# A gated recurrent layer and a routed two-layer block on eight cores: another queue order, folded layers from f16 parts, an attention bias as a column, five weights split on POOL

## The chip, the cores and the metric

The kernel runs on all 8 cores of one Trainium2 chip. Each core works on one half of one of the 4 sequences. The metric is the device time in microseconds of the slowest core, as the median of several runs; lower is better. One core has the engines TensorE (PE, with its weight loads as PEld), VectorE (DVE), ScalarE (ACT), GpSimd (POOL) and SyncE (SP), each with its own queue, and they meet only at semaphores. The four compute engines read and write SBUF, the local memory; matmuls end in PSUM, eight banks of 128 x 512 f32.

## What is computed

The reference, cut to its core (x is 4 x 1024 x 128, EXP is 512, the experts are 8 blocks of 256 tokens, each with its own weights):

```python
mod = silu(c) @ wmod                      # six rows of 128: shift, scale, gate, twice
h = layernorm(x) * (1 + ca) + sa
x_in   = silu(h @ W1 + b1)
x_skip = silu(h @ W2 + b2)
z = sigmoid(x_in @ Wz + bz);  a = 1 - z
b = z * (x_in @ Wh + bh)
s_t = a_t * s_(t-1) + b_t                 # along the sequence
x = x + ga * ((x_skip + s) @ Wo + bo)
h = layernorm(x) * (1 + cb) + sb
xa = (layernorm(h) * ln_g + ln_b) @ attn_w + attn_b + h
up = gelu(xa @ w1[e] + b1[e])
y  = up @ w2[e] + b2[e]
x = x + gb * gelu(y @ next_w + next_b)
```

## The kernel before

**Tiling.** A core takes 1024 token columns: 512 of the first half of its sequence (only their carried state is wanted; a core that owns the first half gets zeros there) and 512 of its own. Activations stand turned, features on the 128 partitions and tokens along the row, in J = 4 planes of 128 features for the 512-wide layers. The own 512 tokens are taken in three parts, PARTS: two tiles of 128 tokens, then one, then one; so there are four groups, group 0 with 512 columns and groups 1 to 3 with 256, 128 and 128.

**Products.** Where it matters, a weight w times 64 and an activation v are each split into an f16 high part and an f16 low part, and a product is three f16 matmuls, w_hi v_hi + w_lo v_hi + w_hi v_lo (product, L872, L873, L876). High parts are a copy to f16 (POOL at L300, ACT at L380 and L385), low parts are one DVE instruction with two inputs in SBUF, 64 w - w_hi (split_lo, L534). Other products are f32 matmuls. The second expert layer and the next layer have nothing nonlinear between them, so the kernel multiplies their weights ahead of use (fold, L1071, four f32 matmuls of 128 x 128 for each of two experts, copied out by ACT at L456) and applies the folded weight once (contract, L1085).

**Stages in PE's queue.** Matmuls on zeros (keep_busy, L881) while the first DMAs run; the modulation; transposes of the normalised tiles (L886); W1 for group 0 (high parts L895, then L902 and L905); the gate product of group 0 plane by plane (gate_front, L938 and L942), with two small products between its second and third plane; W1 and W2 for the own tokens; hidden_front, the Wh product of group 0, four output planes j of 12 matmuls of 512 columns, with mean_of_attention (L928) ahead of plane 2, and ahead of plane 3 a wait for s_wa_ready, that is for a DVE instruction (L785) which uses that mean; then gate and hidden planes, output blocks and the expert block of the parts in turn.

**DVE's queue around the change.** Low parts and statistics in the front; then wh_lo (L534), the gates of the residuals (L715 to L722), the gated Wo (L729), xg (L735, the residual with its bias), the attention bias (L740); then for group 0, plane by plane, driven (L599, b from PSUM and z) and scanned (L617, the scan), with L785 behind the first scan; then the low parts of up0 and up1, the two expert weights.

**POOL's queue around the change.** Reciprocal roots (L307), w1_hi and wz_hi (L300), two broadcasts (L333), and own_low (L313): xin_lo = xin - xin_hi for the own tokens, four instructions of 128 x 512 with two inputs in SBUF. gate_plane(1, 0) on PE waits for all four. ACT makes the xin_hi for it (L412), loads its sigmoid table and makes z and a of group 0 (L422, L424).

All orders are written out by hand in the queues. SP starts all loads in a fixed order; the last four are up0, dn0, up1 and dn1.

## Time and profile before

| | us |
|---|---|
| median of 3 runs (lowest to highest) | 82.35 (82.06 to 82.39) |
| the profiled execution's own time | 82.41 |
| span of its slowest core (core 1) | 80.9 |
| spans of all cores | 79.2 to 80.9 |
| busy on core 1: PE, PEld, DVE, ACT, POOL | 73.7, 51.3, 56.3, 46.4, 23.2 |
| share of the chain that ended last: PE, DMA, DVE, ACT | 82%, 8%, 2%, 1% |

How to read it: busy times are sums of the instructions' records, and matmuls overlap in a pipeline, so a matmul with 512 columns has a record of 0.38 us but starts 0.216 us after the one ahead of it; the distance of starts is what it costs. Between the span and the time of the run lie 1.5 us that no engine's record covers.

### The profile page before, as it was taken

The page shows a single profiled execution, that of the slowest core. Times are in us where ns is not written, and L with a number is a line of the kernel's source. Part 1 is how long each engine was busy: PE and PEld are TensorE (multiplying, and loading weights), DVE is VectorE, ACT ScalarE, POOL GpSimd, SP SyncE. Part 2 cuts the span into 40 slices and gives each one's busy share as a digit, 9 for nine tenths or more (in the row PEclk, how much of TensorE's full clock was granted, in tenths as well). Part 3 has the DMA queues.
Part 4 walks back from the last instruction along what each step waited for, and adds up shares of the span by engine and source line. Part 5 has one row for each costly group of instructions (what it writes and reads, how often), then busy time and mean ns, then how long its engine had stood idle before and what let it go on. Part 6 is the DMA issues. An engine that isn't in the chain of part 4 may idle for free.

```text
span 80.9 us, 2040 instructions; the slowest of 8 cores (79.2 to 80.9 us)
## 1 busy us (share of the span) xinstructions
PE 73.7 (91%) x602; PEld 51.3 (63%) x602; DVE 56.3 (70%) x159; ACT 46.4 (57%) x104; POOL 23.2 (29%) x41
## 2 busy tenths in 40 slices
PE   0999459999999999999999999999999999989950
PEld 0363324446464444454468898999999999669940
DVE  2077773979969987019999908998899998752330
ACT  3312226996330899999954740378357812884940
POOL 5015363950300000992000000335426602740000
PEclk9999999999999999999999999999999999999999
DMA  0747899987541000000000000000000000000022
GB/s 0 227 122 161 225 366 326 253 262 173 202 188 44 0 0 4 0 0 0 0 8 0 0 0 0 0 4 8 0 0 12 0 0 0 0 12 0 4 69 61
DMA packets 3035, 5.52 MB, mean 68 GB/s; under 512 B 336, under 2 KB 976, under 8 KB 3024
## 3 DMA queue, kind: packets, MB, share of 16 engines
q1 hardware_dynamic: 2880, 5.33, 22.7%
q8 instruction: 5, 0.08, 0.4%
q10 hardware_dynamic: 144, 0.07, 0.3%
q14 instruction: 6, 0.05, 0.2%
HBM read 5.13 MB, written 0.26 MB: 67 GB/s over the span
## 4 chain that ended last, share of the span: by engine, by line
PE 82%; DMA 8%; DVE 2%; issue 2%; ACT 1%; SPq 1%; POOL 1%; DVEq 0%; ACTq 0%; POOLq 0%
PE bank L872 15%; PE bank L873 15%; PE bank L876 15%; PE bank L938 9%; DMA w_raw<-w 8%; PE bank L1085 5%; PE bank L942 4%; PE bank L1071 2%; PE bank L1004 2%; PE bank L1032 2%; PE bank L1001 1%; PE bank L1057 1%; PE bank L905 1%; PE bank L1065 1%; PE bank L1058 1%
## 5 line engine op out<-in xcount | busy, mean ns | idle before, releaser
L876 PE MATMUL bank<-xin_lo,wh_hi 128*128 128x128 f16 (+2 forms) x64 | 15.9, 272 | 0.0
L872 PE MATMUL bank<-xin_hi,wh_hi 128*128 128x128 f16 (+2 forms) x64 | 15.9, 272 | 0.0
L873 PE MATMUL bank<-xin_hi,wh_lo 128*128 128x128 f16 (+2 forms) x64 | 15.9, 272 | 0.0
L599 DVE SCALAR_TENSOR_TENSOR bb<-bank,bh,z 128x128 f32<-128x128 f32 (+2 forms) x16 | 7.4, 465 | 6.2 <-ACT z L422 4.2
L307 POOL TENSOR_TENSOR rstd<-var_eps,minus_half 128x2 f32<-128x2 f32 (+1 forms) x10 | 6.6, 661 | 12.9 <-DVE var_eps L553 12.9
L422 ACT ACTIVATE z<-bank,lead_sb 128x128 f32<-128x128 f32 (+2 forms) x16 | 7.5, 472 | 4.3 <-PE bank L876 4.2
L872 PE MATMUL bank<-xin_hi,wz_hi 128*128 128x128 f16 (+1 forms) x48 | 9.8, 237 | 0.0
L876 PE MATMUL bank<-xin_lo,wz_hi 128*128 128x128 f16 (+1 forms) x48 | 9.8, 237 | 0.0
L873 PE MATMUL bank<-xin_hi,wz_lo 128*128 128x128 f16 (+1 forms) x48 | 9.8, 237 | 0.0
L319 POOL TENSOR_TENSOR s_lo<-wh_raw,s_hi 128x256 f16<-128x256 f32 (+1 forms) x7 | 4.4, 622 | 18.2 <-ACT s_hi L435 18.2
L313 POOL TENSOR_TENSOR xin_lo<-hs,xin_hi 128x512 f16<-128x512 f32 x4 | 4.5, 1158 | 11.6 <-ACT xin_hi L412 11.6
L881 PE MATMUL bank<-zeros 128*128 128x512 f16 x14 | 6.1, 581 | 1.9 <-DVE zeros L742 1.9
L876 PEld LDWEIGHTS bank<-xin_lo,wh_hi 128*128 128x128 f16 x64 | 6.3, 98 | 2.1
L424 ACT ACTIVATE a<-bank,minus_bz 128x128 f32<-128x128 f32 (+2 forms) x16 | 7.6, 473 | 0.0
L873 PEld LDWEIGHTS bank<-xin_hi,wh_lo 128*128 128x128 f16 x64 | 6.3, 98 | 2.0
L872 PEld LDWEIGHTS bank<-xin_hi,wh_hi 128*128 128x128 f16 x64 | 6.3, 98 | 2.0
L435 ACT ACTIVATE s_hi<-wh_raw 128x256 f16<-128x256 f32 (+1 forms) x8 | 2.9, 363 | 6.4 <-DVE wh_raw L625 6.4
L938 PE MATMUL bank<-xin_hi,wz_hi 128*128 128x512 f16 x16 | 6.1, 379 | 0.0
L938 PE MATMUL bank<-xin_hi,wz_lo 128*128 128x512 f16 x16 | 6.1, 379 | 0.0
L617 DVE TENSOR_TENSOR_SCAN hs<-a,bb 128x512 f32<-128x512 f32 x4 | 4.9, 1225 | 0.7 <-DVE bb L599 0.7
L625 DVE SCALAR_TENSOR_TENSOR wh_raw<-hs,skip 128x128 f32<-128x128 f32 (+1 forms) x12 | 4.8, 410 | 0.3 <-DVE hs L617 0.2
L389 ACT ACTIVATE xm_hi<-bank,shift,scale 128x256 f16<-128x256 f32 (+1 forms) x3 | 1.9, 635 | 5.4 <-PE bank L886 5.4
(140 smaller groups left out, 178.2 us busy)
## 6 DMA issues: line engine op xcount, KB each, us to landing
wz_raw<-wz SPq DMA_DIRECT2D x4, 256.0 KB, 7.3
wh_raw<-wh SPq DMA_DIRECT2D x2, 512.0 KB, 10.0
w_raw<-w SPq DMA_DIRECT2D x2, 256.0 KB, 6.6
up_raw<-up SPq DMA_DIRECT2D x2, 256.0 KB, 13.1
dn_raw<-dn SPq DMA_DIRECT2D x2, 256.0 KB, 12.9
mid_sb<-mid SPq DMA_DIRECT2D x1, 384.0 KB, 8.7
lead_sb<-lead SPq DMA_DIRECT2D x1, 271.5 KB, 3.3
lead_sb<-own SPq DMA_DIRECT2D x1, 256.0 KB, 7.0
```

Of the source, the lines that this page charges most:

```text
L307: nc.gpsimd.tensor_tensor(rstd[n][:, at], var_eps[n][:, at], minus_half[:, 0:len(tiles)], ALU.pow).then_inc(s_rstd[n], 1)
L313: nc.gpsimd.tensor_tensor(xin_lo[:, j, N:], xin_plane(1, j), xin_hi[:, j, N:], ALU.subtract).then_inc(s_xin_lo1, 1)
L422: nc.scalar.activation(z[:, j, at], gate_bank(grp, j), ACT.Sigmoid, scale=UNSCALE, bias=cols[:, C_BZ + j:C_BZ + j + 1]).then_inc(s_z, 1)
L424: nc.scalar.activation(a[:, j, at], gate_bank(grp, j), ACT.Sigmoid, scale=-UNSCALE, bias=minus_bz[:, j:j + 1]).then_inc(s_a, 1)
L599: nc.vector.scalar_tensor_tensor(out=bb[:, j, at], in0=hidden_bank(grp, j), scalar=bh64[:, j:j + 1], in1=z[:, j, at], op0=ALU.add, op1=ALU ...
L617: nc.vector.tensor_tensor_scan(hs[:, j, GROUPS[grp]], a[:, j, at], bb[:, j, at], state, ALU.mult, ALU.add).then_inc(s_scan, 1)
L625: nc.vector.scalar_tensor_tensor(out=out[:, j, part_cols(p)], in0=hs[:, j, GROUPS[p + 1]], scalar=UNSCALE, in1=skip[:, j, part_cols(p)], o ...
L872: nc.tensor.matmul(psum, w_hi[n][:, block, w_cols], v_hi, start=first, stop=False)
L873: nc.tensor.matmul(psum, w_lo[n][:, block, w_cols], v_hi, start=False, stop=False)
L876: return nc.tensor.matmul(psum, w_hi[n][:, block, w_cols], v_lo, start=False, stop=final)
L881: nc.tensor.matmul(psum[:], zeros[:, 0:P], zeros[:], start=True, stop=True)
L938: nc.tensor.matmul(bank[4 + j][:], w["wz"][:, i, plane(j)], xin_hi[:, i, 0:N], start=i == 0 and w is w_hi, stop=False)
```

## The change

It consists of these parts:

- **Five weights.** WHOLE loses wn, dn0 and dn1, so these too get f16 parts. POOL makes the high parts of up0, up1, wn, dn0 and dn1 (split_hi_whole), ahead of own_low and behind a wait for xm_lo of the own tokens. DVE makes the five low parts behind gate_residual1 and ahead of driven(0, 0). Before, ACT made the high and DVE the low parts of up0 and up1, both behind group 0.
- **Fold.** Each of the eight f32 matmuls becomes three f16 ones; ACT's copy out takes the factor 1/4096.
- **Attention bias.** It becomes one column that is added where the turned layout is read: ab_column is made by one DVE instruction of 128 x 1, attended_high adds it as ACT's bias, attended_low as a scalar. Gone are lb_wide (POOL), attention_bias (DVE) and the three additions `biased` (POOL); the product with the attention weight has one column instead of 128.
- **Front.** Both pairs of transposes stand ahead of the first W1 matmul; the f32 copy xm of the first 512 columns is made by ACT, not by DVE; the four matmuls with w1_lo all stand ahead of the wait for xm_lo.
- **Next layer's bias.** Its product and its DVE instruction move into group 0: the product behind mean_of_attention, the instruction behind the first scan; PE waits for it ahead of plane 3.
- **Order.** From group 1 on, the queues of PE, ACT and DVE are in another order, written out instruction by instruction; mixed_low(1, 1) moves from DVE to POOL; the statistics of the second part go tile by tile; the last contraction has its own bank (7 in place of 0).

The core of the diff:

```diff
-WHOLE = ("wa", "wn", "dn0", "dn1")
+WHOLE = ("wa",)
@@ block.gpsimd
+            def split_hi_whole(n):
+                pool.wait_ge(s_raw[n][0], 16)
+                nc.gpsimd.tensor_scalar(w_hi[n][:], raw[n][:], WSCALE, 1.0, ALU.mult, ALU.mult).then_inc(s_w_hi[n], 1)
...
             broadcast(silu_wide, silu_c[:], s_wide)
-            pool.wait_ge(s_lead_in, 16)
-            broadcast(lb_wide, cols[:, C_LB:C_LB + 1], s_lb_wide)
             rsqrt(1, 2, X_SETS[2])
             rsqrt(1, 3, X_SETS[3])
+            pool.wait_ge(s_xm_lo, 3)
+            for n in ("up0", "up1", "wn", "dn0", "dn1"):
+                split_hi_whole(n)
             own_low()
@@ block.scalar
             for k in range(2):
                 turned1_high(k)
+                turned1_full(k)
             front_planes()
...
-            gate_planes(0)
-            for n in ("up0", "up1"):
-                split_hi(n)
+            for j in range(J):
+                gate_value(0, j)
+                gate_rest(0, j)
@@ block.vector
-            turned1_full(0)
             turned1_low(0)
             split_lo("w1")
-            turned1_full(1)
             turned1_low(1)
...
-            nc.vector.tensor_copy(ab_part[:], bank[1][:, P:2 * P]).then_inc(s_ab, 1)
+            nc.vector.tensor_tensor(ab_column[:], bank[1][:, 0:1], cols[:, C_AB:C_AB + 1], ALU.add).then_inc(s_ab, 1)
...
             gate_rows()
             gate_residual1()
-            attention_bias()
+            for n in ("up0", "up1", "wn", "dn0", "dn1"):
+                split_lo(n)
             dve.wait_ge(s_bias, 2)
             driven(0, 0)
             scanned(0, 0)
+            next_bias_column()
             dve.wait_ge(s_wa_mean, 1)
             nc.vector.tensor_tensor(raw["wa"][:, 0], raw["wa"][:, 0], bank[3][:, 0:D], ALU.subtract).then_inc(s_wa_ready, 1)
             for j in range(1, J):
                 driven(0, j)
                 scanned(0, j)
-            for n in ("up0", "up1"):
-                split_lo(n)
             split_lo("wo", wo_gated)
@@ block.tensor
-                    if j == 0:
-                        pe.wait_ge(s_xm_lo, 2)
+                pe.wait_ge(s_xm_lo, 2)
+                for j in range(J):
                     nc.tensor.matmul(bank[j][:], w_hi["w1"][:, 0, plane(j)], xm_lo[:, at], start=False, stop=True
                                      ).then_inc(s_xin_psum, 1)
...
                     if j == 3:
+                        pe.wait_ge(s_next_bias, 1)
                         pe.wait_ge(s_wa_ready, 2)
...
-                    mm = nc.tensor.matmul(folded_bank[e][:, plane(j)], raw[f"dn{e}"][:, 0, plane(j)], raw["wn"][:, 0],
-                                          start=j == 0, stop=j == J - 1)
+                nc.tensor.matmul(at, w_hi[n][:, 0, plane(j)], w_hi["wn"][:, 0], start=j == 0, stop=False)
+                nc.tensor.matmul(at, w_lo[n][:, 0, plane(j)], w_hi["wn"][:, 0], start=False, stop=False)
+                mm = nc.tensor.matmul(at, w_hi[n][:, 0, plane(j)], w_lo["wn"][:, 0], start=False, stop=j == J - 1)
```

What it moves, first on PE at the start of the program, from the first transposes (ident, n) to the W1 matmuls for group 0 (w_hi and w_lo are the parts of w1). Before:

```order
L886 MATMUL bank<-ident,n 128x128 x2
L881 MATMUL bank<-zeros 128x512
L895 MATMUL bank<-xm_hi,w_hi 128x256 x4
L886 MATMUL bank<-ident,n 128x128 x2
L881 MATMUL bank<-zeros 128x512 x2
L895 MATMUL bank<-xm_hi,w_hi 128x256 x4
L902 MATMUL bank<-xm_hi,w_lo 128x512
L905 MATMUL bank<-xm_lo,w_hi 128x512
```

And now:

```order
L907 MATMUL bank<-ident,n 128x128 x2
L902 MATMUL bank<-zeros 128x512
L907 MATMUL bank<-ident,n 128x128 x2
L902 MATMUL bank<-zeros 128x512
L916 MATMUL bank<-xm_hi,w_hi 128x256 x4
L902 MATMUL bank<-zeros 128x512
L916 MATMUL bank<-xm_hi,w_hi 128x256 x4
L923 MATMUL bank<-xm_hi,w_lo 128x512 x4
L926 MATMUL bank<-xm_lo,w_hi 128x512 x4
```

The second transposes now stand ahead of the first matmul that needs w1, and the four matmuls with w1_lo ahead of the first one that needs xm_lo.

Second, on DVE, from the gated Wo to the second plane of group 0. Before:

```order
L729 TENSOR_TENSOR wo_raw<-wo_raw,gates 128x512
L732 TENSOR_TENSOR rows_sb<-rows_sb,gates 128x128
L735 TENSOR_TENSOR xg<-lead_sb,rows_sb 128x128 x4
L740 TENSOR_TENSOR rows_sb<-rows_sb,ab_part 128x128
L599 SCALAR_TENSOR_TENSOR bb<-bank,bh,z 128x512
L617 SCALAR_TENSOR_TENSOR hs<-a,bb 128x512
L785 TENSOR_TENSOR mid_sb<-mid_sb,bank 128x128
L599 SCALAR_TENSOR_TENSOR bb<-bank,bh,z 128x512
```

And now:

```order
L751 TENSOR_TENSOR wo_raw<-wo_raw,gates 128x512
L754 TENSOR_TENSOR bo_rows<-bo_rows,gates 128x128
L757 TENSOR_TENSOR xg<-lead_sb,bo_rows 128x128 x4
L563 SCALAR_TENSOR_TENSOR up_lo<-up_raw,up_hi 128x512 x2
L563 SCALAR_TENSOR_TENSOR wn_lo<-mid_sb,wn_hi 128x128
L563 SCALAR_TENSOR_TENSOR dn_lo<-dn_raw,dn_hi 128x512 x2
L634 SCALAR_TENSOR_TENSOR bb<-bank,bh,z 128x512
L652 SCALAR_TENSOR_TENSOR hs<-a,bb 128x512
L724 TENSOR_SCALAR next_bias<-bank,lead_sb 128x2
L802 TENSOR_TENSOR mid_sb<-mid_sb,bank 128x128
```

Five low parts with two inputs in SBUF stand between xg and the first `bb` (driven(0, 0)), and one small instruction ahead of the one that PE waits for (mid_sb is the attention weight).

Third, on POOL, from the broadcasts to own_low (xin_lo<-hs,xin_hi). Before:

```order
L333 TENSOR_SCALAR silu_wide<-ones,silu_c 128x128
L333 TENSOR_SCALAR lb_wide<-ones,lead_sb 128x128
L307 TENSOR_TENSOR rstd<-var_eps,minus_half 128x2 x2
L313 TENSOR_TENSOR xin_lo<-hs,xin_hi 128x512 x4
L319 TENSOR_TENSOR s_lo<-wh_raw,s_hi 128x256 x4
```

And now:

```order
L328 TENSOR_SCALAR silu_wide<-ones,silu_c 128x128
L311 TENSOR_TENSOR rstd<-var_eps,minus_half 128x2 x2
L305 TENSOR_SCALAR up_hi<-up_raw 128x512 x2
L305 TENSOR_SCALAR wn_hi<-mid_sb 128x128
L305 TENSOR_SCALAR dn_hi<-dn_raw 128x512 x2
L317 TENSOR_TENSOR xin_lo<-hs,xin_hi 128x512 x4
L323 TENSOR_TENSOR s_lo<-wh_raw,s_hi 128x256 x4
```

The five high parts stand where POOL had nothing, and the four instructions of own_low keep their place behind them.

## Rows read from the trace of the kernel before

**Rows 1.** The page, its first line.

```profile
span 80.9 us, 2040 instructions; the slowest of 8 cores (79.2 to 80.9 us)
```

**Rows 2.** PE on core 1, in time: start us, us, instruction [idle before <-releaser].

```profile
9.15 0.60 PE L895 MATMUL bank<-xm_hi,w_hi 128*128 128x256 f16 x4 [1.04 <-POOL w_hi L300]
...
12.31 0.38 PE L905 MATMUL bank<-xm_lo,w_hi 128*128 128x512 f16 x1 [0.73 <-DVE xm_lo L585]
...
13.82 0.38 PE L938 MATMUL bank<-xin_hi,wz_hi 128*128 128x512 f16 x1
```

**Rows 3.** POOL, DVE and ACT in the same stretch on core 1.

```profile
8.23 0.62 POOL L300 TENSOR_SCALAR w_hi<-w_raw 128x512 f16<-128x512 f32 x1 [0.83 <-DMA w_raw<-w]
...
10.73 0.55 DVE L580 TENSOR_SCALAR xm<-bank,scale,shift 128x256 f32<-128x256 f32 x1 [0.46 <-ACT xm_hi L389]
...
12.78 0.69 ACT L396 ACTIVATE xin_hi<-bank,lead_sb 128x512 f16<-128x512 f32 x1 [2.16 <-PE bank L905]
```

**Rows 4.** The chain that ended last: start us, us that the pieces took, count.

```profile
19.81 0.12 PE bank L1121 x2
19.92 0.33 PE bank L1126 x2
...
56.13 0.22 PE bank L1004 x4
...
67.52 0.89 PE bank L1071 x8
```

**Rows 5.** PE on core 1 near its end: two starts with idle time between.

```profile
71.22 0.27 PE L1024 MATMUL bank<-ident,h 128*128 128x128 f32 x1
71.62 0.30 PE L1042 MATMUL bank<-ident,xa 128*128 128x128 f32 x1
```

**Rows 6.** DVE on core 1, from wh_lo to the instruction that PE waits for.

```profile
25.78 2.49 DVE L534 SCALAR_TENSOR_TENSOR wh_lo<-wh_raw,wh_hi 128x512 f16<-128x512 f32 x4
...
31.67 0.28 DVE L740 TENSOR_TENSOR rows_sb<-rows_sb,ab_part 128x128 f32<-128x128 f32 x1
36.11 0.75 DVE L599 SCALAR_TENSOR_TENSOR bb<-bank,bh,z 128x512 f32<-128x512 f32 x1 [4.15 <-ACT z L422]
...
38.18 0.26 DVE L785 TENSOR_TENSOR mid_sb<-mid_sb,bank 128x128 f32<-128x128 f32 x1
```

**Rows 7.** PE on core 1, the first matmul of hidden_front's plane 3.

```profile
38.87 0.38 PE L872 MATMUL bank<-xin_hi,wh_hi 128*128 128x512 f16 x1
```

**Rows 8.** POOL on core 1, the first three instructions of own_low.

```profile
32.49 3.38 POOL L313 TENSOR_TENSOR xin_lo<-hs,xin_hi 128x512 f16<-128x512 f32 x3 [11.57 <-ACT xin_hi L412]
```

**Rows 9.** Groups by line and shape, core 1: count | busy us, mean ns.

```profile
L300 POOL TENSOR_SCALAR wz_hi<-wz_raw 128x512 f16<-128x512 f32 x4 | 2.4, 617 | 3.4 <-DMA wz_raw<-wz 3.4
```

**Rows 10.** Core 5, DVE and then POOL in the same two microseconds.

```profile
13.48 1.10 DVE L534 SCALAR_TENSOR_TENSOR wz_lo<-wz_raw,wz_hi 128x512 f16<-128x512 f32 x1
14.49 1.09 DVE L589 TENSOR_TENSOR xin_lo<-xin,xin_hi 128x512 f16<-128x512 f32 x1
...
13.18 1.87 POOL L300 TENSOR_SCALAR wz_hi<-wz_raw 128x512 f16<-128x512 f32 x2 [1.25 <-DMA wz_raw<-wz]
```

**Rows 11.** Core 1, DVE's sums and one of POOL's subtractions.

```profile
50.20 0.41 DVE L625 SCALAR_TENSOR_TENSOR wh_raw<-hs,skip 128x256 f32<-128x256 f32 x1
...
51.58 0.65 DVE L625 SCALAR_TENSOR_TENSOR wh_raw<-hs,skip 128x256 f32<-128x256 f32 x1
...
51.27 0.67 POOL L319 TENSOR_TENSOR s_lo<-wh_raw,s_hi 128x256 f16<-128x256 f32 x1 [14.28 <-ACT s_hi L435]
```

**Rows 12.** Core 7, PE's first W1 matmuls, then two stretches of one us each.

```profile
8.53 0.95 PE L895 MATMUL bank<-xm_hi,w_hi 128*128 128x256 f16 x4 [1.33 <-POOL w_hi L300]
...
9.00:10.00 1.00, 1.00 (x6) 0.73 (x4) 0.75 (x2) 0.00 (x0) 0.80 (x1) 0.50 0.97 131
...
12.00:13.00 1.00, 1.00 (x6) 0.48 (x5) 0.35 (x1) 0.53 (x1) 0.45 (x1) 0.98 1.05 401
```

The columns of a stretch: its length, then busy us (count) of PE, PEld, DVE, ACT and POOL, granted clock of TensorE, DMA share, GB/s.

**Rows 13.** POOL on core 1, a broadcast while DVE ran two instructions.

```profile
14.68 1.32 POOL L333 TENSOR_SCALAR silu_wide<-ones,silu_c 128x128 f32<-128x128 f32 x1
```

More of the change, by code:

```diff
@@ L228, in width, with part_of @@
             return len(PARTS[p]) * P
+        def part_of(i):
+            return [p for p in range(len(PARTS)) if i in PARTS[p]][0]
         def expert(p):
@@ L390, in turned1_high, with turned1_full @@
                                      bias=shift1[:]).then_inc(s_xm_hi, 1)
+            def turned1_full(k):
+                act.wait_ge(s_n1T_psum, k + 1)
+                nc.scalar.activation(xm[:, turn_cols(k)], turned1_bank[k], ACT.Identity, scale=scale1[:],
+                                     bias=shift1[:]).then_inc(s_xm, 1)
             def front_planes():
@@ L491, in _ @@
+            gate_rest(1, 1)
+            gate_value(1, 2)
+            gate_rest(1, 2)
+            gate_value(1, 3)
             mixed_high(0, 0)
+            gate_rest(1, 3)
             mixed_high(0, 1)
-            gate_planes(2, (0,))
+            gate_value(2, 0)
+            gate_rest(2, 0)
+            gate_value(2, 1)
+            gate_rest(2, 1)
             mixed_high(0, 2)
-            gate_planes(2, range(1, 3))
             mixed_high(0, 3)
-            gate_planes(2, (3,))
-            for j in range(2):
-                mixed_high(1, j)
@@ L500, in _ @@
-            gate_planes(3, range(2))
+            gate_value(2, 2)
+            gate_rest(2, 2)
+            gate_value(2, 3)
+            mixed_high(1, 0)
+            gate_rest(2, 3)
+            mixed_high(1, 1)
+            gate_value(3, 0)
+            gate_rest(3, 0)
+            gate_value(3, 1)
+            gate_rest(3, 1)
             mixed_high(1, 2)
-            gate_planes(3, (2,))
+            gate_value(3, 2)
+            gate_rest(3, 2)
             mixed_high(1, 3)
-            gate_planes(3, (3,))
+            turned2(0)
@@ L929, in mean_of_attention @@
                                  ).then_inc(s_wa_mean, 1)
+                nc.tensor.matmul(bank[3][:, D:D + POSTS], raw["wn"][:, 0], cols[:, C_EB2:C_EB2 + POSTS], start=True, stop=True
+                                 ).then_inc(s_next_bias_psum, 1)
             def gate_front(i):
@@ L1124, in shift_through_attention @@
             def shift_through_attention():
-                pe.wait_ge(s_lb_wide, 1)
-                nc.tensor.matmul(bank[1][:, P:2 * P], lb_wide[:], raw["wa"][:, 0], start=True, stop=True
+                pe.wait_ge(s_lead_in, 16)
+                nc.tensor.matmul(bank[1][:, 0:1], raw["wa"][:, 0], cols[:, C_LB:C_LB + 1], start=True, stop=True
                                  ).then_inc(s_lb_psum, 1)
@@ L1180, in _ @@
-            attention(0)
-            fold(0, range(1, 2))
-            for j in range(2, 4):
-                output_block(2, j)
-            fold(0, range(2, J))
-            pe.wait_ge(s_b, J * LAST + 2 * J)
-            fold(1, range(2))
+            gate_plane(1, 0)
+            gate_plane(1, 1)
+            hidden_plane(1, 0)
+            hidden_plane(1, 1)
+            gate_plane(1, 2)
+            gate_plane(1, 3)
+            hidden_plane(1, 2)
+            hidden_plane(1, 3)
+            gate_plane(2, 0)
@@ new lines, in _ @@
+            gate_plane(2, 1)
+            gate_plane(2, 2)
+            hidden_plane(2, 0)
+            hidden_plane(2, 1)
+            output_block(0, 0)
+            output_block(0, 1)
+            output_block(0, 2)
+            output_block(0, 3)
+            gate_plane(2, 3)
+            hidden_plane(2, 2)
+            gate_plane(3, 0)
+            hidden_plane(2, 3)
+            gate_plane(3, 1)
+            gate_plane(3, 2)
+            hidden_plane(3, 0)
+            hidden_plane(3, 1)
@@ L1187, in _ @@
+            hidden_plane(3, 2)
+            turn_h2(0)
+            gate_plane(3, 3)
+            output_block(1, 0)
+            output_block(1, 1)
+            output_block(1, 2)
+            output_block(1, 3)
+            attention(0)
+            hidden_plane(3, 3)
+            fold(0, 0)
+            fold(0, 1)
+            residual_start()
+            fold(0, 2)
+            fold(0, 3)
             attention_turn(0)
-            fold(1, range(2, 3))
+            fold(1, 0)
+            output_block(2, 0)
@@ L1189, in _ @@
+            output_block(2, 1)
+            output_block(2, 2)
             turn_h2(1)
-            fold(1, range(3, J))
+            output_block(2, 3)
             expand_high(0, 0)
             expand_low(0, 0)
+            fold(1, 1)
             attention(1)
+            fold(1, 2)
+            fold(1, 3)
             expand_high(0, 1)
             expand_low(0, 1)
+            contract(0, 0)
+            attention_turn(1)
             turn_h2(2)
-            attention_turn(1)
+            turn_x1(0)
@@ L1263 @@
             columns += list(eb1[e].reshape(J, P))
-        columns += [eb2[e] for e in experts] + [np.asarray(L0_ffn_next_b)]
+        columns += [eb2[e] for e in experts] + [np.asarray(L0_ffn_next_b), np.asarray(L0_ffn_attn_b)]
         core_in = dict(shared)
```

388 lines of the change are left out of this document (183 added, 205 removed).

## The prediction

> **What bounds the kernel now.** I read the page first, then the spans of the cores, the chain, and the queues in time. The span is 80.9 us [rows 1] in a run of 82.41 us, so 1.5 us lie around it; the median of the runs shown is 0.06 us lower. A difference of 0.5%, 0.41 us, is about the least that a measurement of this kernel can tell from none. The chain is 82% PE, and in time PE has no idle record between its start on the second plane of W1 and the expert block: from 12.31 us on [rows 2] it is one dense stream. So three things can move the end: how early that stream starts, how much is in it, and whether something breaks it.
>
> Before it starts, PE waits 1.04 us for w1_hi and 0.73 us for xm_lo [rows 2]; the gate product starts at 13.82 us. Near the end there are nine small gaps, 1.2 us together, the largest 0.29 us in front of 71.62 (the matmul at 71.22 takes two steps of 0.055) [rows 5, 4]. The view to keep in mind is another: DVE has all its preparation for group 0 done at 31.67 us plus 0.28 and then idles 4.15 us until ACT has made z [rows 6]. The DVE instruction that PE waits for ahead of plane 3 ends at 38.44 us, and PE gets to plane 3 at 38.87 us [rows 6, 7]. That margin is 0.43 us, and five DVE and five POOL instructions go into the idle time in front of it.
>
> **The change, part by part, on core 1.**
>
> *Front.* The tiles for the second transposes are ready before w1, so those, and ACT's two xm_hi and two xm, run while PE waits for w1_hi. That ends at 8.85 us [rows 3], and the first W1 matmul stays at 9.15. High parts, zeros and high parts are 0.44 + 0.22 + 0.44 us, to 10.25 us; w1_lo is there by then, and the four low products take 0.87 us, to 11.1. xm_lo is ready (DVE no longer makes xm at 10.73 [rows 3]), so the first plane is complete at 11.5 and not at 12.69 (12.31 + 0.38). Add 0.69 and 0.09 us for ACT's xin_hi [rows 3]: gate_front starts at 12.3 in place of 13.82. **-1.5 us**. Cores on which w1 lands earlier gain less here, but their spans are up to 1.7 us shorter [rows 1]. ACT's two xm stand where it waited 2.16 us [rows 3]; without that cover they would cost about what they cost DVE, 0.55 us each [rows 3].
>
> *Attention bias.* The product of 128 columns takes 0.33 us on the chain, one of a single column 0.12 us [rows 4]. **-0.2 us**. Three additions on POOL, one on DVE go too; they hid behind PE. The next layer's bias product only moves. Its DVE instruction takes 0.15 us of the 0.43 us margin, and its product gives 0.12 us of it back.
>
> *Fold.* Eight f32 matmuls at 0.222 us (0.89 us for eight half records [rows 4]) become 24 f16 ones at 0.056 us (0.22 us for four [rows 4]): 1.78 us become 1.34. **-0.4 us**.
>
> *Order.* The new order runs two of group 1's four hidden planes ahead of its last two gate planes, so DVE gets its long list of b, scans and sums earlier, and the fold's small matmuls stand between the steps of the expert block. Walking the queues with the rows' durations I find PE waiting there for a few tenths in place of 1.2 us. Between 0 and -1.2 I take **-0.7 us**. The copy with a factor, the column as bias and the other bank cost what they did.
>
> These four give -2.8 us, 79.6 us. What is left is where the five splits go.
>
> *Five splits.* Alone, a low part costs DVE 0.62 us (2.49 us for four [rows 6]) and a high part costs POOL 0.62 us [rows 9]; wn is a quarter. DVE needs 2.6 us and has 4.15. But look at the two engines together. On core 5, DVE instructions of the same size start 1.01 us apart in place of 0.62, while two of POOL's take 1.87 us in place of 1.23 [rows 10]: each waits for the other, in turn, and DVE pays 0.4 us for each of POOL's. On core 1 a sum with two inputs in SBUF takes 0.65 us beside a subtraction on POOL, and 0.41 us alone; it seems to start at 51.82, which is 0.12 us ahead of the end of POOL's [rows 11]. One of own_low takes 1.13 us alone (3.38 us for three [rows 8]), so it holds DVE up for 0.9 us.
>
> Count, with every start of before moved up by the 1.7 us that PE is then ahead. wh_lo starts at 24.1 and DVE's preparation would be done at 30.0. Now POOL makes the five high parts beside it: 4 x 0.4 + 0.15 us, of which some 0.4 falls in DVE's own waits, +1.4 us. own_low becomes ready at 30.8 (32.49 - 1.7 [rows 8]) and needs 4.5 us of POOL, while DVE still has xg and the five low parts to do, each with two inputs in SBUF: +3.6 us. So the splits end at 30.0 + 2.6 + 1.4 + 3.6 = 37.6 us, where z is ready for driven(0, 0) at 34.4 (36.11 - 1.7 [rows 6]). That is 3.2 us late, the margin takes 0.4, and PE stands in front of plane 3 for **+2.8 us**. Behind the late DVE instructions are the scans of group 0, and behind those PE's group 1; but PE is as late as they are. Bounds: 0 (DVE is never held up) and 4 us (nothing of POOL falls in waits, and every xg instruction meets one of own_low). I take 2.8, from the rows of the same forms.
>
> The Trainium skill, SBUF — State Buffer, "Who interferes with whom", has this as a rule that speaks against the change: a VectorE instruction with two SBUF inputs and a GpSimd instruction that reads SBUF exclude each other, and the one that is first keeps the shared ports for its whole length. The rows agree in kind, not in length: what DVE paid on core 5 was 0.4 us for an instruction of 0.62.
>
> *The clock behind it.* On core 7, PE waited 1.33 us for w1_hi and then ran at a granted clock of 0.50, that is 1.2 GHz, until it was back at 0.98 in the stretch from 12 us on [rows 12]: about 3.4 us at the lower level of the two. On core 1 a wait of 1.04 us did not do it [rows 2]. A wait of 2.8 us is twice core 7's. PE's stream is dense behind it, so 3.4 us at half speed cost **+1.7 us** (0 if the clock holds; in 3.4 us, no more).
>
> Sum: -1.5 - 0.2 - 0.4 - 0.7 + 2.8 + 1.7 = +1.7 us on 82.41, 84.1 us; on the median 84.0.
>
> **The rivals.**
>
> *1: DVE keeps the way.* When DVE has its next instruction queued it may win each time. For it: a broadcast on POOL with little to do took 1.32 us at 14.68, across two DVE instructions [rows 13]. Then DVE loses 1.3 us to the high parts and at most one own_low, 0.9 us: 34.8 us, which the margin covers. own_low comes later, up to 1.1 us after PE wants it for group 1 at 39.9 (plane 3's 38.87 [rows 7] and its 2.6 us, less the lead). 82.41 - 2.8 + 0 to 1.1: 79.6 to 80.7, likeliest 80.0. Against it: wz_hi got in ahead of the next DVE instruction both times on core 5 [rows 10], and own_low, like wz_hi and unlike the broadcast, takes no column from SBUF. This is the case on the other side. It decides at the end of the five low parts: below 34.8 us on core 1 the change is a gain, above 37 it is none.
>
> *2: The clock holds.* The stall is there, but PE was dense for 20 us before it, which on core 7 it was not. 84.1 - 1.7 = 82.4 us, no change. Against it: the wait is twice as long as the one that lowered the clock.
>
> *3: POOL keeps the ports for its whole length.* Then each own_low costs DVE 1.13 and not 0.9 us and each high part 0.62 and not 0.4: 0.8 + 0.8 us more, 85.7 us. Against it is the sum that started 0.12 us ahead of POOL's end [rows 11], and core 5's distances. This is the result that the sentence of the Trainium skill on the shared ports gives.
>
> That the fold is no cheaper is a matter of 0.4 us and stays inside the ranges.
>
> **How the numbers follow.** The forecast, stall and lower clock, 0.50, with a range of its own from 83.0 to 84.9 (stall 2.0 to 3.5 us). Rival 1 0.29, rival 2 0.12, rival 3 0.09. Leaving out rival 3 and the outer ends, the range is 79.6 to 84.9. Faster by over 0.41 us: rival 1 and a sliver of rival 2, 0.31. Within 0.41 us: most of rival 2, 0.10. Slower: the forecast and rival 3, 0.59.
>
> **What would show it.** In the profile after: gate_front starts near 12.3 us on the slow core (front); the fold's 24 records at 0.056 us (fold); durations of wh_lo, xg and the five low parts on DVE of 1 us and more beside POOL's, the last low part ending near 37.6; a wait on PE of 2.8 us in front of plane 3 with DVE as releaser; a granted clock of 0.50 for some 3 us behind it; few waits from group 1 on. The forecast is wrong if the low parts take 0.6 us each beside own_low, or if no wait of over 1 us stands in PE's row between 30 and 45 us.

## The result, and the profile after

| us | runs | median | lowest to highest |
|---|---|---|---|
| before | 4 | 82.25 | 82.06 to 82.39 |
| after | 4 | 87.09 | 86.93 to 87.24 |

The changed kernel takes 1.058 times as long (95% interval 1.055 to 1.062), 4.8 us more. The forecast was 84.0 us, with a range up to 84.9. The profiled run took 86.93 us. Its spans and clocks, core by core:

```profile
core 0: 82.5 us, clock 1.000
core 1: 83.2 us, clock 0.979
core 2: 83.7 us, clock 0.980
core 3: 83.4 us, clock 0.980
core 4: 85.4 us, clock 0.960
core 5: 83.6 us, clock 0.980
core 6: 82.1 us, clock 1.000
core 7: 83.9 us, clock 0.975
```

There are three kinds of core: about 82.1 us at full clock (in three of the four runs), about 83.6 at 0.98, and in each run one or two at 0.96 with 85.4 to 85.7 us. The last kind sets the time. Core 4 is the one to read. First the page's groups: PE's largest wait has a new releaser.

```profile
L893 PE MATMUL bank<-xin_hi,wh_hi 128*128 128x128 f16 (+2 forms) x64 | 16.8, 284 | 3.2 <-DVE mid_sb L802 3.2
```

PE on core 4, in time: the front, the wait ahead of plane 3, the first matmul of group 1, the one other wait behind that, and the last product.

```profile
7.23 0.56 PE L907 MATMUL bank<-ident,n 128*128 128x128 f32 x2 [0.74 <-DVE n L603]
...
8.45 0.61 PE L907 MATMUL bank<-ident,n 128*128 128x128 f32 x2 [0.45 <-DVE n L603]
...
13.99 0.38 PE L961 MATMUL bank<-xin_hi,wz_hi 128*128 128x512 f16 x1 [0.28 <-ACT xin_hi L396]
...
42.49 0.38 PE L893 MATMUL bank<-xin_hi,wh_hi 128*128 128x512 f16 x1 [3.23 <-DVE mid_sb L802]
...
46.76 0.27 PE L893 MATMUL bank<-xin_hi,wz_hi 128*128 128x256 f16 x1
...
62.39 0.27 PE L1032 MATMUL bank<-wo_hi,s_lo 128*128 128x128 f16 x2 [0.40 <-POOL s_lo L323]
...
81.44 1.06 PE L1111 MATMUL bank<-xin,folded 128*128 128x128 f32 x8
```

The same core by stretches (length, then busy us (count) of PE, PEld, DVE, ACT and POOL, granted clock, DMA share, GB/s). The granted clock is at 0.50, the lower of its two levels (1.2 and 2.4 GHz), twice: in the front, from 9 to 12 us, and behind the wait, from 43 to 46 us.

```profile
8.00:9.00 1.00, 0.55 (x4) 0.40 (x4) 0.55 (x2) 0.90 (x2) 0.22 (x1) 0.90 0.97 242
9.00:10.00 1.00, 1.00 (x6) 0.54 (x5) 1.00 (x2) 0.84 (x2) 0.00 (x0) 0.50 0.98 338
...
12.00:13.00 1.00, 1.00 (x6) 0.39 (x4) 0.30 (x1) 0.00 (x0) 0.07 (x1) 0.89 1.08 379
...
43.00:44.00 1.00, 1.00 (x4) 0.35 (x3) 0.83 (x2) 0.00 (x0) 0.00 (x0) 0.50 0.00 0
...
46.00:47.00 1.00, 1.00 (x7) 0.47 (x6) 0.45 (x1) 0.00 (x0) 0.00 (x0) 0.82 0.00 0
```

DVE on core 1, where the forecast was made [rows 6]:

```profile
23.84 3.41 DVE L563 SCALAR_TENSOR_TENSOR wh_lo<-wh_raw,wh_hi 128x512 f16<-128x512 f32 x4
27.17 0.63 DVE L790 TENSOR_SCALAR mid_sb<-mid_sb,lead_sb 128x128 f32<-128x128 f32 x1
27.72 0.61 DVE L791 TENSOR_SCALAR minus_bz<-lead_sb 128x4 f32<-128x4 f32 x1
...
30.63 4.74 DVE L757 TENSOR_TENSOR xg<-lead_sb,bo_rows 128x128 f32<-128x128 f32 x4
35.29 1.28 DVE L563 SCALAR_TENSOR_TENSOR up_lo<-up_raw,up_hi 128x512 f16<-128x512 f32 x2
36.49 0.28 DVE L563 SCALAR_TENSOR_TENSOR wn_lo<-mid_sb,wn_hi 128x128 f16<-128x128 f32 x1
36.69 1.28 DVE L563 SCALAR_TENSOR_TENSOR dn_lo<-dn_raw,dn_hi 128x512 f16<-128x512 f32 x2
37.90 0.74 DVE L634 SCALAR_TENSOR_TENSOR bb<-bank,bh,z 128x512 f32<-128x512 f32 x1
```

And POOL beside it [rows 8]:

```profile
24.15 1.87 POOL L305 TENSOR_SCALAR up_hi<-up_raw 128x512 f16<-128x512 f32 x2 [5.35 <-DVE xm_lo L615]
...
30.56 4.66 POOL L317 TENSOR_TENSOR xin_lo<-hs,xin_hi 128x512 f16<-128x512 f32 x4 [2.25 <-ACT xin_hi L412]
```

The four wh_lo take 3.41 us in place of 2.49 beside the high parts, and two small instructions behind them 0.63 and 0.61 in place of 0.28 and 0.16. The four xg are the surprise: 4.74 us where the kernel before takes 0.90, in step with four own_low. The five low parts run at full speed behind them. They end at 37.97 us; the forecast was 37.6.

**The ledger.** Behind the start of gate_front PE's stream is so regular that it can be cut at three points: gate_front's start, group 1's first matmul, and the end of the last product. The slowest core before [rows 2] goes on with:

```profile
41.46 0.27 PE L872 MATMUL bank<-xin_hi,wz_hi 128*128 128x256 f16 x1
...
77.60 0.39 PE L1085 MATMUL bank<-xin,folded 128*128 128x128 f32 x2
```

| us | before, core 1 | after, core 4 | difference | forecast |
|---|---|---|---|---|
| start of gate_front | 13.82 | 13.99 | +0.17 | -1.5 |
| from there to group 1 | 27.64 | 32.77 | +5.13 | +2.8 (stall), +1.7 (clock), -0.2 (bias column) |
| from there to the last end | 36.53 | 35.74 | -0.79 | -1.1 (fold, order) |
| sum | 77.99 | 82.50 | +4.51 | +1.7 |

The bias column stands in the second line since its product, at 19.92 us [rows 4], lies ahead of group 1. The two profiled runs differ by 86.93 - 82.41 = 4.52 us, so nothing is missing. To say what is in each line needed experiments.

### The profile page after: what moved, and what is told of

Read it like the earlier page. It is cut to its first block, busy times and chain, and to the rows that moved or that the text cites. A ratio compares the mean times of both kernels' runs of the same rounds, so it can differ in the third digit from the quotient of the medians.

```text
span 85.4 us, 2090 instructions; the slowest of 8 cores (82.1 to 85.4 us)
## 1 busy us (share of the span) xinstructions
PE 75.4 (88%) x610; PEld 51.4 (60%) x610; DVE 62.2 (73%) x158; ACT 46.0 (54%) x104; POOL 25.1 (29%) x43
## 4 chain that ended last, share of the span: by engine, by line
PE 68%; DVE 15%; issue 6%; DMA 4%; POOL 2%; ACT 2%; DVEq 1%; ACTq 0%; POOLq 0%
PE bank L893 11%; PE bank L897 11%; PE bank L894 11%; PE bank L961 8%; PE bank L1111 4%; DVE xg L757 4%; DMA lead_sb<-lead 4%; PE bank L965 4%; PE bank L916 2%; DVE bb L634 2%; PE bank L1056 1%; PE bank L923 1%; DVE dn_lo L563 1%; DVE up_lo L563 1%; DVE wh_raw L660 1%
## 5 line engine op out<-in xcount | busy, mean ns | idle before, releaser
L893 PE MATMUL bank<-xin_hi,wh_hi 128*128 128x128 f16 (+2 forms) x64 | 16.8, 284 | 3.2 <-DVE mid_sb L802 3.2
L897 PE MATMUL bank<-xin_lo,wh_hi 128*128 128x128 f16 (+2 forms) x64 | 16.8, 284 | 0.0
L894 PE MATMUL bank<-xin_hi,wh_lo 128*128 128x128 f16 (+2 forms) x64 | 16.6, 281 | 0.0
L323 POOL TENSOR_TENSOR s_lo<-wh_raw,s_hi 128x256 f16<-128x256 f32 (+1 forms) x8 | 4.9, 625 | 23.6 <-ACT s_hi L438 23.6
L454 ACT ACTIVATE xin<-bank,lead_sb 128x128 f32<-128x128 f32 (+1 forms) x12 | 4.3, 401 | 1.2 <-PE bank L1089 1.1
L894 PEld LDWEIGHTS bank<-xin_hi,wz_lo 128*128 128x128 f16 x48 | 4.7, 98 | 0.3
L893 PEld LDWEIGHTS bank<-xin_hi,wz_hi 128*128 128x128 f16 x48 | 4.7, 98 | 0.3
```

The lines of the kernel that those rows point to most:

```text
L323: nc.gpsimd.tensor_tensor(s_lo[:, j, at], s32[:, j, at], s_hi[:, j, at], ALU.subtract).then_inc(s_s_lo[p][j], 1)
L893: nc.tensor.matmul(psum, w_hi[n][:, block, w_cols], v_hi, start=first, stop=False)
L894: nc.tensor.matmul(psum, w_lo[n][:, block, w_cols], v_hi, start=False, stop=False)
L897: return nc.tensor.matmul(psum, w_hi[n][:, block, w_cols], v_lo, start=False, stop=final)
```

## The experiments

Twelve experiments, one of them the changed kernel once more. Four ran on chip 8 (the stall in the kernel before, the bias column alone, "warmer still" and "colder"), the eight others on chip 5; the chip of the first measurement is not on record. "Full-clock cores" are those of all of a kernel's runs whose mean granted clock is 0.99 or more; their median span is the steadiest number here. The kernel before has 80.1 us on both chips (218 of 248 cores on chip 5, 203 of 224 on chip 8), the changed one 82.1 in the first measurement (5 of 32). "Body" is the time from gate_front's start to the last product's end in the profiled run, the same within 0.03 us on most cores of a kernel: 64.17 us before. A median over runs is given beside them, since the metric is the slowest core's.

### The low parts behind group 0

```diff
-            for n in ("up0", "up1", "wn", "dn0", "dn1"):
-                split_lo(n)
             dve.wait_ge(s_bias, 2)
...
             split_lo("wo", wo_gated)
+            for n in ("up0", "up1", "wn", "dn0", "dn1"):
+                split_lo(n)
```

> The changed kernel with VectorE's five low parts (up0, up1, wn, dn0, dn1) moved behind group 0, after the low part of wo; GpSimd's five high parts stay where they are. Theory (the stall is DVE taking turns with own_low): xg still meets own_low and still takes about 4.7 us, ending near 37.3; the 2.6 us of low parts go from in front of driven(0, 0), which starts near 37.3 and not 39.9; PE's wait ahead of plane 3 falls from 3.2 to about 0.6 us. If that no longer lowers the clock, 87.1 - 2.6 - 1.7 = 82.8 us; if it does, 84.5 us. Rival (the five low parts are what is slow, and own_low would spread over whatever follows): without them xg takes under 2 us and the wait is gone altogether, 87.1 - 3.2 - 1.7 = 82.2 us, with xg's duration as the sign.

Measured: xg 4.73 us on core 2, driven(0, 0) at 35.6 us, and this in its list of waits:

```profile
PE bank L893 <- DVE mid_sb L800: 0.6, 1, 0.6
```

Full-clock cores 79.8 us, none in the profiled run at 0.50 behind the wait, lowest run 81.71 us. The theory holds to the tenth (its 37.3 us was worked out on core 4, which is 1.7 us later) and its rival falls: xg is slow without any low part behind it. The expected 82.8 us is not what the median shows (83.88): in three of four runs one core alone took 81.9 to 82.9 us. On core 1 of the profiled run, which has its gate_front at 15.28 us, PE's matmuls on zeros are still 0.43 us apart at 6.27 us (3 in 1.44 us) and stay so until about 13.9; that core came up to full speed only behind the front. The view gives its clock there as 1.00, but that is no reading: it gives 1.00 from 2 to 4 us on core 2 as well, where the matmuls are just as slow. Ahead of a core's first recorded change the clock has to be taken from the distance of the matmuls.

### The high parts behind own_low too

```diff
             pool.wait_ge(s_xm_lo, 3)
+            own_low()
             for n in ("up0", "up1", "wn", "dn0", "dn1"):
                 split_hi_whole(n)
-            own_low()
```

> As the run before, and GpSimd's five high parts behind own_low as well. Theory (the high parts beside wh_lo shift DVE by about 1 us, so that xg lands on own_low): the four wh_lo take 2.5 us again in place of 3.4, xg takes 0.9 us and is over before own_low begins at 32.6, no wait of over 0.3 us ahead of plane 3, clock at full behind it: 87.1 - 3.2 - 1.7 = 82.2 us, and the five low parts behind group 0 cost 0 to 0.6 us. Rival (own_low meets xg whatever the high parts do, since DVE's list is long): xg still over 3 us, wait of 0.6 us and more, 82.8 to 84.5 us as in the run before.

Measured, DVE on core 1:

```profile
24.04 2.49 DVE L563 SCALAR_TENSOR_TENSOR wh_lo<-wh_raw,wh_hi 128x512 f16<-128x512 f32 x4
...
29.12 0.90 DVE L757 TENSOR_TENSOR xg<-lead_sb,bo_rows 128x128 f32<-128x128 f32 x4
34.38 0.75 DVE L634 SCALAR_TENSOR_TENSOR bb<-bank,bh,z 128x512 f32<-128x512 f32 x1 [4.36 <-ACT z L420]
```

xg is over at 30.02 us; own_low begins at 30.75. No wait ahead of plane 3, full clock behind it. From the start of wh_lo to the start of xg it is 5.08 us here and 6.79 in the changed kernel, so the five high parts had cost DVE 1.7 us. Full-clock cores 79.2 us, 0.9 below the kernel before; body 63.89. The median over all ten runs is 82.03 us beside 82.32 of before (no gain that can be claimed), but the four runs without a late core are at 80.94 to 81.20. In the others a core was at a mean of 0.975 to 0.977 (7 of 80 cores, median 80.8 us; on core 3 of the profiled run the 0.50 lies in the front, from 9 to 12 us) or was late at full clock.

### xg as one instruction

```diff
-                for i in range(PT):
-                    nc.vector.tensor_tensor(xg[:, i], x_all[:, TILES // 2 + i], bo_rows[:], ALU.add)...
+                nc.vector.tensor_tensor(xg[:], x_all[:, TILES // 2:],
+                                        bo_rows[:].unsqueeze(1).broadcast_to([P, PT, D]), ALU.add)...
```

> The changed kernel with the four additions of xg (128 columns each) as one instruction of 512 columns; nothing else moves. Theory (GpSimd's instructions each get one turn, and VectorE pays about 0.95 us for each own_low, whatever the size of its own instruction): xg takes 0.9 + 1.0 = 1.9 us in place of 4.7, and the three other own_low fall on up0_lo, up1_lo and wn_lo, which then take 1.6, 1.6 and 1.2 us in place of 0.62, 0.62 and 0.28; the low parts still end near 39.6 us, and the time stays at 87.1 within 0.4. Rival (small VectorE instructions are what loses; one of 512 columns runs beside GpSimd or pays 0.4 us): the low parts end near 37.5, the wait falls to 1.1 us or less, 84.5 us or less.

Measured, DVE on core 1:

```profile
32.86 1.63 DVE L756 TENSOR_TENSOR xg<-lead_sb,bo_rows 128x512 f32<-128x512 f32 x1
34.42 3.20 DVE L563 SCALAR_TENSOR_TENSOR up_lo<-up_raw,up_hi 128x512 f16<-128x512 f32 x2
37.54 1.24 DVE L563 SCALAR_TENSOR_TENSOR wn_lo<-mid_sb,wn_hi 128x128 f16<-128x128 f32 x1
38.70 1.28 DVE L563 SCALAR_TENSOR_TENSOR dn_lo<-dn_raw,dn_hi 128x512 f16<-128x512 f32 x2
```

This is turn-taking seen plainly. Three low parts in a row are each longer by 0.96 us (up_lo 1.6 for 0.64, wn_lo 1.24 for 0.28), xg takes 1.63 us where the four small ones took 0.90 alone, one for each own_low, and the fifth instruction is back at 0.64. The low parts end at 39.98 us, with 3.0 us of PE waiting behind them: the size of DVE's own instruction makes no difference. The Trainium skill, SBUF — State Buffer, "Who interferes with whom", says that the instruction that is first keeps the shared ports and the other blocks; the traces agree, less some 0.2 us of overlap for each pair (in the changed kernel own_low takes 1.16 us, 4.66 for four, and DVE pays 0.96, 4.74 less 0.90 for four).

The time was 90.74 us and not 87.1. The unchanged kernel, measured again on this chip, shows the same excess.

### The changed kernel again, as a control

> The changed kernel once more, as the control beside the next three on one chip. Theory: 87.1 us within 0.4, with a wait of 3.2 us ahead of plane 3, a granted clock of 0.50 behind it on most cores, and one or two cores with a second stretch at 0.50 in the front, which are the slowest. Rival (the size of the loss belongs to the chip of the first measurement): another chip gives over 0.8 us more or less.

Measured: 90.45 us (89.83 to 91.61), so the loss is not the same in every measurement, as the rival says; whether the chip makes the difference is not shown, as the first one's is not on record. In every run two to eight cores, mostly in pairs, are at a mean clock of 0.88 to 0.92. Core 6, by stretches:

```profile
48.00:50.00 2.00, 2.00 (x21) 1.79 (x19) 0.74 (x3) 0.82 (x2) 0.00 (x0) 1.00 0.00 0
...
52.00:54.00 2.00, 2.00 (x18) 1.66 (x16) 0.89 (x3) 1.09 (x3) 0.00 (x0) 0.81 0.00 0
54.00:80.00 26.00, 26.00 (x321) 24.80 (x320) 18.43 (x67) 13.54 (x40) 7.98 (x14) 0.81 0.01 3
```

From 51 us on, some 10 us behind the stall, its clock is at 0.81 for the rest of the kernel, which makes the part behind group 1 4.4 us longer (40.12 in place of 35.74). No run of the first measurement had a core below 0.95. So here the change costs 8 us and not 4.8, and the second part is again clock. The 18 runs of the kernel before beside it show nothing like it.

### PE kept busy in the stall

```diff
                     if j == 3:
+                        pe.wait_ge(s_a, 1)
+                        keep_busy(bank[4], 12)
                         pe.wait_ge(s_next_bias, 1)
```

> The changed kernel with twelve matmuls on zeros (0.22 us each, 2.6 us) ahead of PE's wait for plane 3, in a bank that ACT has read already; the wait itself stays. Theory (the idle time in the stall lowers the clock, which costs the 1.7 us behind it): granted clock 0.98 and over behind the stall on all cores, plane 3 starts within 0.2 us of before, 87.1 - 1.7 = 85.4 us on the slowest core. Rival (the clock falls for another reason, such as the load of the stream behind it, or the slow core's time comes from its drop in the front alone): no change, 87.1 us within 0.4.

Measured: 83.8 to 84.5 us in three runs, 86.04 in one with a late core; no core of 32 below 0.99. Full-clock cores 82.1 us, the same as in the changed kernel, and PE leaves for plane 3 when DVE lets it:

```profile
37.63 2.54 PE L902 MATMUL bank<-zeros 128*128 128x512 f16 x11
40.83 0.38 PE L893 MATMUL bank<-xin_hi,wh_hi 128*128 128x512 f16 x1 [0.66 <-DVE mid_sb L802]
```

The stall is there in full (31.10 us from gate_front to group 1), and everything that the clock took is gone, the 0.81 as well: 6.3 us beside the control on the same chip, with 2.6 us of matmuls on zeros. The expected 85.4 us was for a loss of 1.7 us, which was all that the clock took in the first measurement only.

### A stall in the kernel before

```diff
+            for k in range(4):
+                nc.vector.tensor_tensor_scan(delay[:, k], zeros[:], zeros[:], 0.0, ALU.mult, ALU.add)
             driven(0, 0)
```

> The kernel before with four scans of zeros (1.2 us each, into a buffer of their own) on VectorE ahead of driven(0, 0), and nothing of the change. Each meets one own_low: 31.9 + 4 x 1.14 + 3 or 4 x 0.95 = 39.4 to 40.3 us, so PE waits 2.9 to 3.8 us ahead of plane 3. Theory (the wait alone, and not the change's splits, fold or order, sets off what the clock does behind it): 0.50 behind the wait on most cores, and if this is the chip of the last two calls, 0.81 from some 8 us behind it on two to six cores, 82.4 + 3.3 + 1.7 = 87.4 us without that and 89.5 to 91 us with it. Rival (the clock's loss hangs on the changed kernel's denser stream): full clock behind the wait, 85.3 to 86.2 us.

Measured, on chip 8: 91.32 us (90.74 to 91.53). PE waits 2.52 us ahead of plane 3, less than the 2.9 to 3.8 expected, and in all six runs one pair of cores, 4 and 5 or 6 and 7, is at a mean clock of 0.90 with 89 to 90 us, most others at 0.98 with 84 to 85. Core 4:

```profile
41.06 0.58 PE L875 MATMUL bank<-xin_hi,wh_hi 128*128 128x512 f16 x1 [2.52 <-DVE mid_sb L788]
...
42.00:44.00 2.00, 2.00 (x7) 0.60 (x6) 1.83 (x3) 0.00 (x0) 0.00 (x0) 0.50 0.00 0
...
48.00:50.00 2.00, 2.00 (x21) 1.73 (x20) 1.70 (x4) 1.30 (x4) 0.00 (x0) 1.00 0.00 0
...
56.00:80.00 24.00, 23.55 (x292) 22.69 (x289) 18.89 (x69) 12.35 (x37) 9.10 (x16) 0.81 0.01 2
```

So neither level needs any part of the change: a wait of 2.5 us in the dense stream was enough.

### The old front

```diff
             keep_busy(bank[0], 1)
-            transpose_n1(1)
-            keep_busy(bank[0], 1)
             front_planes_high(0)
-            keep_busy(bank[6], 1)
+            transpose_n1(1)
+            keep_busy(bank[6], 2)
```

and xm made by VectorE again; the rest is the second experiment's.

> e2_highs_later (high parts behind own_low, low parts behind group 0) with the front of the kernel before: first W1 products ahead of the second transposes, two matmuls on zeros between, and VectorE making xm. Theory (the new front gives up to 1.5 us on a core whose w1 lands late and little on the others, and its waits of 0.4 to 0.6 us for n are what lowers the clock on a core now and then): no core with a stretch at 0.50 in the front beyond what the kernel before shows; the slowest core is the one with late w1, 81.2 + 0.7 to 1.2 = 82.1 us. Rival (the drops in the front are the chip's, whatever the order): single cores at a mean clock of 0.976 in about half of the runs, as in e2, and 83 us and more in those.

Measured: 81.93 us over six runs; full-clock cores 79.5 us, body 63.82. So on an ordinary core the new front is worth 0.3 us. As for the clock, 4 of 48 cores were at 0.976 to 0.979, as often as with the new front (7 of 80): the theory's second half falls. The kernel before has such cores as well (30 of 248 on this chip, 19 of 224 on the other, median 80.7 to 80.8 us).

### More and fewer matmuls on zeros in the front

Warmer: in the second experiment's kernel, 5 in place of 3 ahead of the first transposes and 3 in place of 1 behind them. Warmer still: 10 in place of 8 at the start as well. Colder: none of the last three.

> e2_highs_later with four more matmuls on zeros in the front, two ahead of the first transposes and two between the first and the second, where PE waits 0.2 to 0.9 and 0.2 to 0.6 us for n. Theory (the idle time there is what lowers the clock): no core at a mean clock of 0.976, every run between 80.7 and 81.4 us, where e2 had half of its runs at 82.4 to 82.7; gate_front starts within 0.2 us of e2's. Rival (the drop doesn't hang on the idle time): the same share of runs at 82.4 us and over, and 0.2 to 0.4 us for the four matmuls.

> f3_warm_front with ten instead of eight matmuls on zeros at the start. Theory (f3's two slow runs had a core near 80.8 us at a mean clock of 1.00; such a core, like core 1 of e1, is one whose matmuls are still at 0.43 us when the scale and shift products start, and it stays there; more matmuls at the start bring it over): no core above 80.2 us, every run between 80.8 and 81.5 us. Rival (those cores are late because of a DMA, w1 or wz): the same one core in some runs near 80.7 us, the others 0 to 0.2 us later than f3's.

> e2_highs_later without its three matmuls on zeros between the transposes and the W1 products (0.22 us each at full clock). Theory (idle time of PE in the front is what lowers the clock on a core now and then; f3, with four more, had no core at 0.976 in 48, e2 and f4, with these, 19 in 176): the share goes up clearly, a core at 0.98 or less in nearly every run and several in some, 82.4 us and more in at least 5 of 6 runs. Rival (chance, or something ahead of these three): the share of e2, half of the runs at 81.0 us.

| kernel | cores at 0.95 to 0.98 | all runs, median us | full-clock cores, us |
|---|---|---|---|
| colder | 32 of 96 | 82.66 | 79.1 |
| second experiment's | 7 of 80 | 82.03 | 79.2 |
| warmer | 0 of 48 | 81.78 | 79.4 |
| warmer still | 0 of 88 | 81.76 | 79.5 |

The kernel with the f32 fold, below, has the second experiment's front too and 12 of 96 such cores, so that front stands at 19 of 176. "Colder" and "warmer still" ran on chip 8 and the other two on chip 5, but the kernel before has about as many low cores on either (8% and 12%) and the same 80.1 us, so the chip is an unlikely reason for the differences. How often a core loses its clock in the front hangs on how idle PE is there. Each step costs the median core 0.1 to 0.2 us and takes cores out of the low level. "Colder" has such a core in 11 of 12 runs, but 82.4 us and more in 8 only, fewer than expected. "Warmer" still has three cores at 80.7 to 80.8 us with a mean clock of 1.00, in three of its six runs, so its theory, every run at 80.7 to 81.4, met half of them (the others are at 82.21 to 82.39); "warmer still" has none above 80.5 in 88, and its eleven runs are within 81.28 to 82.04, where I had expected 80.8 to 81.5. It is 1% below the kernel before: 0.990 (0.987 to 0.994), with a median of 82.64 for that kernel beside it.

### The fold in f32, and the bias column alone

> e2_highs_later with the fold as in the kernel before, eight f32 matmuls instead of 24 in f16, and so without the splits of wn, dn0 and dn1. Theory (the fold's matmuls stand on PE's path): 8 x 0.222 - 24 x 0.056 = +0.4 us against e2 between undisturbed cores, 81.4 to 81.5 us. Rival (they fill time in which PE would wait for the expert block): within 0.1 us of e2, 81.0 to 81.1 us.

Measured: full-clock cores 79.3 us beside 79.2, body 64.12 to 64.22 beside 63.89; the median of its twelve runs is 82.65 us (81.37 to 82.90), with a low core in nine of them. The f16 fold is worth 0.24 us net. The second experiment's kernel has an idle record of 0.18 us for ACT's a in group 1, 0.34 us between the starts, that this one has not. Three low parts fewer stand on DVE here, which is the likely reason; 0.24 + 0.34 is more than the 0.4 us of the matmuls, so what the fold alone gives is known only to lie at 0.24 us or above.

```diff
-            broadcast(lb_wide, cols[:, C_LB:C_LB + 1], s_lb_wide)
...
-                nc.tensor.matmul(bank[1][:, P:2 * P], lb_wide[:], raw["wa"][:, 0], start=True, stop=True
+                nc.tensor.matmul(bank[1][:, 0:1], raw["wa"][:, 0], cols[:, C_LB:C_LB + 1], start=True, stop=True
...
-                                                   scalar=rstd[3][:, i:i + 1], in1=h2_biased[:, i], op0=ALU.mult, op1=ALU.add
+                                                   scalar=rstd[3][:, i:i + 1], in1=h2[:, i], op0=ALU.mult, op1=ALU.add
```

> The kernel before with the attention bias as a column alone: a product of one column, no additions on GpSimd, the column as bias where the result is copied. Forecast term: the front's product 0.33 to 0.12 us, -0.2 us on PE's path. Rival (three additions on GpSimd between h2 and xa are on the path of the expert block too): -0.4 us or more. Undisturbed cores of before have spans near 80.0 us; theory 79.8, rival 79.6 or less.

Measured: 82.04 us, 0.994 of the kernel before (0.991 to 0.998); full-clock cores 79.8 us, body 63.95 beside 64.17. Forecast -0.2, measured -0.22: 0.08 ahead of group 1, where the product stands (it takes 0.31 us between starts before and 0.22 in the changed kernel), and 0.15 behind it. The second part lies where the three additions on POOL went, which the forecast took to be hidden; which of the changes there gives it is not shown.

## Why the prediction was off, step by step

- **Five splits, stall.** Right in place and releaser, 0.5 us short in size: 2.8 us forecast, 3.2 on the wait, +3.3 on the time (31.09 us from gate_front to group 1 on core 0, which kept its clock, less the second experiment's 27.79). The end of the splits, 37.6, was met within 0.4 us on core 1. What I described wrongly is who pays: not the low parts, but the four small xg ahead of them. The sum was nearly the same since each own_low is paid once, by whichever DVE instruction is next. Taking 0.9 us for each was right (0.96), and so was 0.4 for each high part; but none of these fell into DVE's own waits, so they cost 1.7 us and not 1.4.
- **The clock behind it.** Right in the first measurement: 32.77 - 31.09 = +1.68 us, forecast +1.7. Cores 0 and 6 kept the clock after the same wait, so rival 2 holds for single cores; the slowest of the eight was such a core in none of the runs. In the later measurements, on chips 5 and 8, a stage at 0.81 follows, which nothing in the trace of before could show, and which adds 3 us and more.
- **Front: the first step that failed.** -1.5 us was worked out on core 1, where it came out as -1.85 (11.97 in place of 13.82). But core 1 was the latest of eight because w1 came late there [rows 2]. The middle of the eight starts moved from 12.76 to 12.43 us only, and the old-front experiment gives 0.3 us. And a core that loses the clock in the front, between 9 and 12 us, gets nothing from the new order. In the kernel before that was core 7 [rows 12], in the changed one it is core 4, the slowest:

```profile
13.50 0.38 PE L938 MATMUL bank<-xin_hi,wz_hi 128*128 128x512 f16 x1
...
13.99 0.38 PE L961 MATMUL bank<-xin_hi,wz_hi 128*128 128x512 f16 x1 [0.28 <-ACT xin_hi L396]
```

  (Core 3 in the second experiment's profiled run has 14.29.) Core 4 starts 1.6 us behind the middle one, and every run has one or two cores at its mean clock of 0.96. As the time is that of the slowest core, the term is +0.17 and not -1.5. That the new order causes these drops is not shown: with as many matmuls on zeros a tenth of the cores has them under either order (20 of 208 in the first, second and f32-fold experiments, 61 of 616 with the old front), and core 6 kept its clock through waits for n of 0.94 and 0.46 us, longer than core 4's 0.74 and 0.45. I had used core 7's drop to price the stall and did not ask what the new front would give to such a core.
- **Bias column.** -0.2 forecast, -0.22 measured, but the match is in part luck: the product gave 0.08 of it, and 0.15 came behind group 1, where I had put the gain at nothing. The next layer's bias product, which "only moves", is in the 0.22 us by which the part ahead of group 1 is longer in the second experiment (27.79) than with the bias column alone (27.57).
- **Fold.** -0.4 forecast; 0.24 measured where DVE's low parts come just ahead of group 1. With the low parts ahead of group 0, as in the changed kernel, it was not measured alone.
- **Order: the second step that failed.** -0.7 forecast. From gate_front to the end the changed kernel without its stall would take 27.79 + 35.74 = 63.53 us, and the kernel before with the bias column 63.95. The fold is in the first and not in the second, and is 0.24 of these 0.42 us or more, so the order gave 0.2 at the most. The larger of the old gaps are gone [rows 5], but two new ones stand in their place. On every core PE waits 0.40 us for POOL's s_lo (62.39 on core 4). The likely reason is in the queue: gate_plane(2, 3), twelve matmuls of 0.056 us, stood ahead of the output blocks and now stands behind them, so PE comes 0.67 us earlier to a term that is no earlier. And ahead of attention(0) there is a gap of 0.26 us, on core 1 between these two:

```profile
67.87 0.22 PE L1032 MATMUL bank<-wo_hi,s_lo 128*128 128x128 f16 x1
68.19 0.68 PE L1056 MATMUL bank<-mid_sb,h2T 128*128 128x128 f32 x4
```

I had added up the gaps that would go and not looked for the waits that come in their place.

Against the forecast the front is off by +1.7 us, the part behind group 1 by +0.3 and what stands ahead of group 1 by +0.8 (0.5 of it the stall), the clock by nothing: together +4.5 in place of +1.7. Rival 3 (85.7 us) would have been nearer in its number and is wrong in its mechanism: it takes 1.13 us for each own_low and 0.62 for each high part, and DVE paid 0.96 and 0.40 (1.7 us for four and a quarter).

What stays open: why some cores keep the clock through the same idle time, why one core now and then stays at its first speed through the front, and what makes the clock go to 0.81 in one measurement and not in another. The order alone, without the other parts, was not run.

## What to carry over

Work put into an engine's idle time in front of a late input is free only as long as the whole list ends before that input. In this kernel each GpSimd instruction that read SBUF beside VectorE's cost VectorE its own length less 0.2 us, once; put it where VectorE has nothing to do. With the same five splits behind group 0 the body is 63.89 us in place of 63.53 for the changed kernel without its stall, so 0.4 us in place of 5 (3.3 stall, 1.7 clock). And on eight cores a term belongs to the slowest core of the new kernel: take its gain from the middle core, and ask what it gives on a core that loses its clock; a few matmuls on zeros in PE's idle time are a cheap insurance.
